# Early-fusion block on 8 cores: a new order of all steps, text loaded first, bias parts made in place, small products in two column tiles

## The diff under test

- SCHEDULE is new from end to end; the parts that stand ahead of the first score and at the end are shown. All four text tiles load first; the projections of tile 1 (proj_k.1, proj_v.1, proj_q.1) and the turns of tiles 2 and 3 stand ahead of score.0 and the transposition of the first weights (turn_w.0) behind score.14, where turn_w.0 stood ahead of proj_k.1.
- The bias is loaded as the same row on three partitions, and ScalarE and VectorE make its high, middle and low parts there in four steps; the store and the load of the parts are gone. `ones3` and `bias_rows` have 128 rows, of which 125 are zero.
- k, v and q of the last tile (37 rows) are one step into one bank, in two column tiles; so are the token product (37 rows) and the last tile of `down` (64 rows), each half of the columns in a column tile of its own.
- The clears of the stacks are float32 and of their own semaphores; two steps of two warming matmuls (`warm.2.0`, `warm.2.1`) stand in the list.

```diff
 SCHEDULE = """
-load_text.0 load_w_a.0 load_temps.0 load_bias_a load_text.1 load_w_a.1 load_bias_columns load_raw.0
-load_w_a.2 load_temps.1 prime_exp a_stats.0 a_mean.0 a_eps.0 a_rstd.0 a_norm.0 first_bias.0>0 turn_x.0>1
-a_stats.1 first_bias.1>2 move_normed.0 a_mean.1 a_eps.1 proj_k.0 a_rstd.1 split_bias proj_v.0 scale_k.0
-a_norm.1 clear_q w_max.0 turn_x.1>0 take_v.0 first_bias.2>1 high.0 store_kv w_scale.0 w_inverse.0 proj_q.0
-move_normed.1 store_bias w_norm_d.0 take_q.0 rest_d.0 w_abs.0 middle.0 w_floor.0 low_d.0 load_k0 load_v0_a
-w_add_d.0 load_bias_rows w_take_d.0 load_text.2 load_temps.2 w_quant_d.0 store_q.0 load_text.3 turn_w.0>0
-store_parts.0 load_tok.0 move_w.0 proj_k.1>1 load_patches a_stats.2 load_tok.1 a_mean.2 load_maps a_eps.2
-proj_v.1>0 scale_k.1 a_rstd.2 a_norm.2 a_stats.3 load_q.0 take_v.1 turn_x.2>1 a_mean.3 proj_q.1>2 load_raw.1
-a_eps.3 move_normed.2 a_rstd.3 high.1 load_raw.2 load_temps.4 a_norm.3 score.0 take_q.1 rest_d.1 score.1
...
-h_quant_d.4 move_h.3.0 store_out.1 move_h.3.1 h_turn.4.0>0 down.3>1 move_h.4.0 down.4>0 final.3 store_out.3
+load_text.0 load_w_a.0 load_text.1 load_bias_a load_temps.0 load_w_a.1 load_text.3 clear_first load_w_a.2 load_text.2
+prime_exp load_temps.1 a_stats.0 load_raw.0 a_mean.0 a_eps.0 warm.2.0>0 a_rstd.0 warm.2.1>1 clear_q bias_high
+a_stats.1 first_bias.1>0 a_mean.1 a_norm.0 first_bias.0>1 a_eps.1 clear_stacks turn_x.0>2 first_bias.2>3 move_normed.0
+proj_k.0 a_stats.3 a_mean.3 a_eps.3 proj_v.0 scale_k.0 a_stats.2 a_mean.2 a_eps.2 bias_rest proj_q.0 take_v.0
+a_rstd.1 store_kv bias_middle a_rstd.3 take_q.0 a_norm.1 high.0 bias_low turn_x.1>0 move_normed.1 a_norm.3
+proj_k.1>0 rest_d.0 a_rstd.2 w_max.0 middle.0 proj_v.1>1 scale_k.1 low.0 load_k0 w_scale.0 load_v0_a w_inverse.0
+load_temps.2 w_norm_d.0 proj_q.1>0 load_temps.4 take_v.1 a_norm.2 high.1 store_q.0 w_abs.0 rest.1 store_parts.0
+turn_x.3>1 load_raw.1 take_q.1 turn_x.2>2 w_floor.0 load_feed.4 middle.1 store_q.1 w_add.0 move_normed.2 move_normed.3
+score.0 score.1 max.0 low.1 load_q.0 score.2 exp.0 max.1 w_take.0 store_parts.1 score.3 exp.1 max.2 load_temps.3
...
+final.2 h_turn.4.0>0 store_out.2 down.3>1 move_h.4.0 down.4>0 final.3 store_out.3 final.4 store_out.4
 """
...
-            queue.dma_start(bkvq[:, :], bkvq_in).then_inc(b_at, 16)
+            queue.dma_start(bkvq[:, :], bkvq_in.rearrange("o c -> (o c)").partition_broadcast(3)).then_inc(b_at, 16)
...
-            queue.wait_ge(const_set, 5)
+            queue.wait_ge(first_cleared, 1)
...
-            def load_bias_columns():
-                sp.dma_start(b_cols[:, :], bkvq_in.rearrange("o (p c) -> (o p) c", p=P)).then_inc(b_cols_at, 16)
-
-            def store_bias():
-                sp.wait_ge(b_split, 4)
-                sp.dma_start(bias_s.rearrange("x (p c) -> p x c", p=P), b_parts[:, :, :]).then_inc(b_stored, 16)
-
-            def load_bias_rows():
-                sp.wait_ge(b_stored, 16)
-                sp.dma_start(b3[:, :], bias_s).then_inc(b3_at, 16)
...
-            pool.memset(ones3[:, :], 1.0).then_inc(const_set, 1)
-
-            pool.memset(x_home[:, 0:k0_cols + heads[0] * HALF], 0.0).then_inc(const_set, 1)
+            pool.memset(b3[:, :], 0.0).then_inc(const_set, 1)
...
+            pool.memset(ones3[:, :], 0.0).then_inc(const_set, 1)
+            pool.wait_ge(const_set, 8)
+            pool.memset(ones3[0:3, :], 1.0).then_inc(const_set, 1)
+            pool.wait_ge(const_set, 9)
+
+            def clear_first():
+
+                pool.memset(x_home[:, 0:k0_cols + heads[0] * HALF], 0.0).then_inc(first_cleared, 1)
...
+            def bias_high():
+                act.wait_ge(b_at, 16)
+                act.wait_ge(const_set, 4)
+                copy(b3[0:3, :], bkvq[:, :]).then_inc(b_split, 1)
+
+            def bias_middle():
+                act.wait_ge(b_split, 2)
+                copy(b3[0:3, :], b_rest[:, :]).then_inc(b_split, 1)
...
+            def warm(count, index):
+
+                b, n = bank_of("warm", count, index)
+                ready(pe, emptied[b], n)
+                for _ in range(count):
+                    mm = pe.matmul(bank(b, P, 0, P), ident[:, :], ident[:, :], start=True, stop=True)
+                mm.then_inc(warmed, 1)
...
-                        pe.wait_ge(b3_at, 16)
+                        pe.wait_ge(b_split, 4)
...
+            def project_late():
+
+
+                m = projected[LATE].rows
+                b = bank_free("proj_k", LATE)
+                pe.wait_ge(b_split, 4)
+                xb, xn = bank_of("turn_x", LATE)
+                pe.wait_ge(emptied[xb], xn + 1)
+                for o, n, sides in ((0, D, (0, D)), (D, P, (2 * D, 2 * D + P))):
+                    for side, c0 in enumerate(sides):
+                        pe.matmul(bank(b, m, o, o + n, P // 2 * side), ones3[:, 0:m], b3[:, c0:c0 + n],
+                                  start=True, stop=False)
+                    for a in range(DC):
+                        for side, c0 in enumerate(sides):
+                            mm = pe.matmul(bank(b, m, o, o + n, P // 2 * side), a_xt[:, LATE % 2, a, 0:m],
+                                           wkvq[:, a, c0:c0 + n], start=False, stop=(a == DC - 1))
+                mm.then_inc(filled[b], 1)
...
                 for kc in range(KC_IN):
-                    mm = pe.matmul(bank(b, N_TOK, 0, D), xt_tok[:, kc, :], wt_tok[:, kc, :], start=(kc == 0),
-                                   stop=(kc == KC_IN - 1))
+
+                    for side in range(2):
+                        mm = pe.matmul(bank(b, N_TOK, 0, P, P // 2 * side), xt_tok[:, kc, :],
+                                       wt_tok[:, kc, P * side:P * (side + 1)], start=(kc == 0), stop=(kc == KC_IN - 1))
                 mm.then_inc(filled[b], 1)
...
+                sides = 2 if k == LATE else 1
+                n = D // sides
                 for a, (k0, k1) in enumerate(FF_PIECES):
-                    mm = pe.matmul(bank(b, m, 0, D), c_ht[0:k1 - k0, k % 2, a, 0:m], wd_t[0:k1 - k0, a, :],
-                                   start=(a == 0), stop=(a == FC - 1))
+                    for side in range(sides):
+                        mm = pe.matmul(bank(b, m, 0, n, P // 2 * side), c_ht[0:k1 - k0, k % 2, a, 0:m],
+                                       wd_t[0:k1 - k0, a, n * side:n * (side + 1)], start=(a == 0), stop=(a == FC - 1))
...
+            def bias_rest():
+                dve.wait_ge(b_split, 1)
+                dve.wait_ge(const_set, 9)
+                dve.scalar_tensor_tensor(b_rest[:, :], b3[0:3, :], part_of[:, 0:1], bkvq[:, :], ALU.mult, ALU.add)\
+                    .then_inc(b_split, 1)
+
+            def bias_low():
+                dve.wait_ge(b_split, 3)
+                dve.scalar_tensor_tensor(b3[0:3, :], b3[0:3, :], part_of[:, 1:2], b_rest[:, :], ALU.mult, ALU.add)\
+                    .then_inc(b_split, 1)
```

More of the change, by code:

```diff
@@ L75 @@
[L75 to L79, removed]
@@ L85 @@
[L85 to L89, removed]
@@ L90 @@
[L90 to L104, removed]
@@ new lines @@
+load_tok.0 proj_k.2>6 exp.2 load_patches max.3 w_quant.0 load_tok.1 w_max.1 exp.3 load_maps w_scale.1 score.4
+scale_k.2 load_raw.2 w_inverse.1 score.5 load_q.1 max.4 proj_v.2>6 max.5 exp.4 proj_k.3>7 w_norm_d.1 exp.5
+load_v.1 score.6 w_abs.1 scale_k.3 proj_v.3>7 take_v.2 max.6 high.2 w_floor.1 exp.6 proj_q.2>6 rest_d.2 take_v.3
+w_add_d.1 middle.2 load_k.1 turn_q.0>7 high.3 low_d.2 score.7 move_q.0 w_take_d.1 score.8 take_q.2 score.9
+max.7 rest.3 tok_product>6 max.8 store_q.2 exp.7 w_quant.1 store_parts.2 max.9 exp.8 load_raw.3 score.10 add_tokens
@@ new lines @@
+load_raw.4 exp.9 score.11 load_feed.3 a_stats.4 middle.3 turn_q.1>6 load_raw.5 invert.0.0 max.10 scale_q.0.0
+load_feed.1 score.12 move_q.1 max.11 proj_q.3>7 exp.10 a_mean.4 a_eps.4 exp.11 w_max.2 a_rstd.4 score.13 take_q.3
+turn_w.1>6 a_norm.4 store_q.3 max.12 turn_x.4>7 move_w.1 max.13 exp.12 w_scale.2 score.14 low_d.3 exp.13 score.15
+turn_w.0>6 max.14 store_parts.3 move_normed.4 score.16 max.15 load_q.2 proj_k.4>7 exp.14 invert.0.1 max.16
+exp.15 scale_q.0.1 w_inverse.2 exp.16 score.17 scale_k.4 w_norm.2 score.18 load_v.2 max.17 take_v.4 score.19
@@ new lines @@
+max.27 turn_q.2>7 store_sums.0 max.28 scale_q.1.0 score.29 exp.27 w_take.2 max.29 exp.28 score.30 w_max.4 exp.29
+score.31 max.30 load_q.3 move_w.0 w_quant.2 load_q.4 max.31 exp.30 w_scale.4 w_floor.3 exp.31 score.32 w_inverse.4
+score.33 w_add.3 move_q.2 invert.1.1 max.32 score.34 load_v.3 turn_w.2>6 max.33 exp.32 scale_q.1.1 max.34 exp.33
+score.35 w_take.3 w_inverse.5 weigh.1.0.0>7 exp.34 max.35 move_w.2 load_k.3 weigh.1.0.1 exp.35 w_norm_d.4 weigh.1.0.2
+w_norm.5 w_abs.4 score.36 score.37 max.36 score.38 w_quant.3 weigh.1.0.3 load_attn.0 max.37 exp.36 weigh.1.0.4
@@ new lines @@
+max.38 weigh.1.1.0>6 exp.37 score.39 w_floor.4 exp.38 max.39 score.40 w_add.4 weigh.1.1.1 move_sums.1.0 max.40
```

(36 more changed lines are left out.)

132 lines of the change are left out of this document (64 added, 68 removed).

## The computation

```
h = concat([cls, patches @ W.T + b] + pos, txt)                 # 549 x 256
n = layernorm(h); k, v, q = n @ Wk + bk, n @ Wv + bv, n @ Wq + bq
k, v, q reshaped (not transposed) to 16 heads of 16 x 549
attn = softmax(k^T v * temperature)                             # 549 x 549 per head
h = h + (q @ attn) reshaped back to 549 x 256
h = h + down( silu(gate(n2)) * up(n2) ),  n2 = layernorm(h)     # 704 wide
# each of the three feed-forward products quantises both of its operands to FP4 in blocks of 16
```

## Where the time went without the edit

| | before |
|---|---|
| times, us | 166.04 median (164.98, 166.04, 167.63) |
| profiled execution, us | 166.86 |
| span of its slowest core (7) | 165.1 us; other cores 157.4 to 163.0 |
| TensorE busy | 141.5 us, 86% |
| VectorE busy | 125.8 us, 76% |
| ScalarE busy | 97.1 us, 59% |
| GpSimd busy | 73.5 us, 45% |
| maxima of score units (L1221) | 73 x 717 ns, 49.6 us busy |
| exponentials of score units (L839) | 73 x 721 ns, 51.8 us busy, and 15.0 us for the 73 sums |
| token product (L985) | 12 matmuls, 2.8 us busy |
| loads x_home<-kv_scratch (keys, values of the first group) | issued by SyncE at 19.43 us (two) and by ScalarE at 19.97 and 20.36 us; 2.9 to 3.0 us from issue to landing |
| mean granted TensorE clock, core 7 | 0.917 of full speed |

### One profiled run, no edit

The page is one execution under the profiler, slowest core; times in us unless marked ns, Lnnn a source line. Parts: engine busy times, 40 slices in busy tenths (PEclk is TensorE's granted clock), DMA queues, the critical chain, the costliest instruction groups (busy, mean ns, idle before and its releaser), DMA issues.

```text
span 165.1 us, 2874 instructions; the slowest of 8 cores (157.4 to 165.1 us)
## 1 busy us (share of the span) xinstructions
PE 141.5 (86%) x897; PEld 76.2 (46%) x897; DVE 125.8 (76%) x257; ACT 97.1 (59%) x249; POOL 73.5 (45%) x88
## 2 busy tenths in 40 slices
PE   6897019999999388999989999899999989879792
PEld 6663015565556122234334444444455656647671
DVE  1219993269999979989899779968967999898611
ACT  1203301468956389999999999997824463431310
POOL 7399301120479555713852768144374645033000
PEclk9999555589999959999997899879999999999999
DMA  5812079959961347001244220110011000000110
GB/s 111 247 48 65 6 177 254 290 163 325 230 159 62 81 115 175 1 26 31 57 124 118 54 55 0 38 34 0 0 38 38 18 2 0 0 4 25 48 36 27
DMA packets 15223, 13.54 MB, mean 82 GB/s; under 512 B 3321, under 2 KB 13592, under 8 KB 15209
## 3 DMA queue, kind: packets, MB, share of 16 engines
q1 hardware_dynamic: 14263, 12.48, 28.6%
q10 hardware_dynamic: 946, 0.90, 2.3%
HBM read 9.72 MB, written 3.64 MB: 81 GB/s over the span
## 4 chain that ended last, share of the span: by engine, by line
DVE 18%; PE 14%; issue 7%; ACT 5%; SPq 3%; DMA 3%; POOL 2%; DVEq 0%; ACTq 0%; POOLq 0%
PE ps L1124 5%; PE ps L1097 4%; DVE neg_max L1221 3%; SPq L511 3%; ACT probs L839 3%; PE ps L1056 2%; DVE h_small L1154 2%; PE ps L1070 2%; DVE temp_home L1264 2%; DMA k_stack<-split_scratch 2%; ACT steps_home L904 1%; DVE scaled_home L1174 1%; DMA split_scratch<-kv_parts 1%; DVE scaled_home L432 1%; DVE x_home L1150 1%
## 5 line engine op out<-in xcount | busy, mean ns | idle before, releaser
L1221 DVE TENSOR_REDUCE neg_max<-ps 128x1 f32<-128x549 f32 x73 | 49.6, 717 | 8.8 <-PE ps L1056 8.6
L839 ACT ACTIVATE probs<-ps,neg_max 128x549 f32<-128x549 f32 x73 | 51.8, 721 | 7.2 <-DVE neg_max L1221 6.7
L1056 PE MATMUL ps<-v_stack,k_stack 128*128 128x275 bf16 (+3 forms) x132 | 24.0, 305 | 3.7 <-ACT probs L839 3.4
L1070 PE MATMUL ps<-probs,q_scaled 128*32 128x275 f32 (+5 forms) x340 | 26.5, 396 | 0.0
L1097 PE MATMUL ps<-w_gate_up_t,x_home 128*128 128x352 f32 (+2 forms) x80 | 25.0, 485 | 1.1 <-issue 0.8
L966 PE MATMUL ps<-kvq_w_home,a_normed_t 128*128 128x256 f32 (+1 forms) x60 | 21.1, 488 | 0.0
L1056 PEld LDWEIGHTS ps<-v_stack,k_stack 128*128 128x128 bf16 (+1 forms) x132 | 8.3, 103 | 23.2 <-ACT probs L839 17.6
L1097 PEld LDWEIGHTS ps<-w_gate_up_t,x_home 128*128 128x128 f32 (+2 forms) x80 | 12.6, 180 | 9.4 <-issue 3.4
L839 ACT ACTIVATION_READ_ACCUMULATOR probs<-ps,neg_max 128x1 f32 x73 | 15.0, 206 | 0.0
L689 POOL TENSOR_TENSOR rstd<-var_eps,minus_half 128x1 f32<-128x1 f32 (+3 forms) x10 | 6.7, 665 | 18.6 <-DVE var_eps L1146 18.6
L904 ACT ACTIVATE steps_home<-scaled_home 128x704 f32<-128x704 f32 (+2 forms) x11 | 8.4, 763 | 10.8 <-DVE scaled_home L432 9.5
(11 more groups left out here) (105 smaller groups left out, 222.9 us busy)
## 6 DMA issues: line engine op xcount, KB each, us to landing
split_scratch<-kv_parts SPq DMA_DIRECT2D x4, 384.0 KB, 3.9
w_raw<-w_rows_dram SPq DMA_DIRECT2D x4, 352.0 KB, 7.2
k_stack<-split_scratch SPq DMA_DIRECT2D x18, 68.6 KB, 3.0
v_stack<-split_scratch SPq DMA_DIRECT2D x18, 68.6 KB, 2.7
h_rows<-txt_dram SPq DMA_DIRECT2D x7, 128.0 KB, 4.5
kvq_w_home<-wkvq_dram ACTq DMA_DIRECT2D x3, 256.0 KB, 6.4
tok_w_home<-tok_wt_dram SPq DMA_DIRECT2D x2, 384.0 KB, 6.0
w_raw<-down_rows_dram SPq DMA_DIRECT2D x2, 352.0 KB, 4.7
```

The source lines that it names most:

```text
L839: act.activation(pt[:, g % PROBS, :], unit_scores(g), ACT.Exp, bias=negmax[:, qi % 2, n:n + 1], accum_out=zsum[:, qi % 2, n:n + 1]).then_i ...
L1056: mm = pe.matmul(bank(2 * slot + f, rows, o, o + s1 - s0, base), weights, columns, start=True, stop=True)
L1070: mm = pe.matmul(bank(b, 32, 0, s1 - s0, 32 * e), qs[lo:lo + k, s, c, j, :], pt[lo:lo + k, slot_of(qi, u), s0:s1], start=(c == 0), stop=(c ...
L1221: dve.tensor_reduce(negmax[:, qi % 2, n:n + 1], unit_scores(g), AX_X, ALU.max, negate=True)\
```

## Measured

Faster: a run takes 6.5% less time than it did.

The kernel with the change takes 155.17 us (median), against 166.83 us for the kernel before, run beside it: a ratio of 0.935, 95% interval 0.923 to 0.948, so about 11 us less. Each of the two medians is over four executions, one of them in a slower state of the chip (163.6 and 175.05 us), which the ratio leaves out.

What follows compares the result with a forecast made beforehand. TensorE's order ahead of the scores and full ScalarE and TensorE within them were taken as the bounds. Head 8.5, end 1.6, smaller products 0.5, less 3, gave 7.6 us: 158.4 us, 154.0 to 164.0 in 8 of 10 cases.

Steps and rivals of the forecast that it cites:

- turn_w.0 idle for 7.75 us: Ahead of the scores: TensorE's order holds tile 1's projections behind this stall until 24.05 us, so the first score starts at 32.50 us.
- gave no wait of its own: Ahead of the scores: the bias parts' round trip through DRAM ended ahead of proj_k.1, so removing it was given no gain.
- the 8.5 us: Ahead of the scores: tile 1's work fills TensorE's idle stretch; the first score comes 8.5 us earlier, at about 24 us.
- the longer clears on GpSimd: In the no-gain case: a cost, of no stated size, set against the 1.6 us at the end.
- Handed on to the end almost whole: In the scores: ScalarE busy 19.72 and TensorE 18.81 of 20 us, so an earlier start reaches the end nearly undiminished.
- 3 us off for later quantisation and for the clock: In the scores: weights quantised later compete with maxima on VectorE, and the clock can fall around 20 us; 3 us lost.
- 0.5 us for smaller products: In the scores: last tile's projections and token product save TensorE about 3 us, counted as 0.5 us since ScalarE is as full.
- The strongest way to no gain: Ahead of score.14 or the feed-forward: stacks, weights' quantisation or DMA queue arrive as late as before; time about 165 us.
- priced at 1.6 us: At the end: the last tile's down product, 2.1 + 1.2 us, halves in two column tiles; 1.6 us, all on the path.

## Review

### Why the prediction was right, and where it was not

The words used here: the head is all ahead of the first exponential of a score, the stage of the scores goes from the first to the last exponential, and the end follows. turn_w.0 is TensorE's transposition of the first feed-forward weights.

- **Main cause: the scores start earlier.** The first exponential stood at 31.4 us on the median core and stands at 23.5 us: 7.9 us, of about 11 us measured in all (166.83 to 155.17 us). On the slowest core of each profile the head gave 7.4 us (34.6 to 27.2). It took two things together: an order in which TensorE's and VectorE's steps on the first weights no longer stand ahead of the work for the first score and the text loads early, and the parts of the bias made in place instead of going through DRAM. With all of the new code under the old order the first exponential stood at 28.7 us (161.32 us, 0.969 of the kernel before); with the new order and the rest of the new code, but the bias parts by way of DRAM, it stood at 31.5 us (163.14 us, 0.989 of the kernel before on that chip).
- **What made the early start possible was mis-told.** The prediction put all of it down to the order: turn_w.0 idle for 7.75 us ahead of the projections of tile 1. It said of the bias parts' way through DRAM that it "gave no wait of its own". That is so in the kernel before, where it ended under cover of the other wait, but it was the next wait in line: with that way put back under the new order, TensorE stood 9.19 us for 4.5 KB. This is the step that failed: a transfer was judged by its wait in the old order and not by when it ends. Its store and load were issued at 14.25 and 20.27 us on core 7 before, so its rows could not be there by 14.75 us, when the new order wants them.
- **What bounds the early start was mis-told as well, and the 8.5 us are in part luck.** The prediction had the first score wait for the keys and values by way of DRAM, at about 24 us, and took 8.5 us from one core, the slowest, whose first score stood at 32.50 us. That core's first score came at 21.4 us, 11.1 us earlier: the loads of the keys are issued from 14.2 us there, 5.2 us earlier than before, and TensorE waits last for the normed tiles 2 and 3 (2.00 and 0.84 us) and not for keys. Over the cores the median first score went from 29.8 to 21.4 us, 8.4 us, and between the slowest cores from 32.5 to 25.2 us. That 8.4 us is near 8.5 us is chance: the start that was too late by 2.6 us met a core that started 2.7 us later than the median one. Of the 8.4 us the first exponential keeps 7.9 us.
- **turn_w.0's stall was one wait of a chain.** Moving turn_w.0 alone, under the old order and with the new code, took 1.0 us off the head. VectorE's steps on the same weights stood ahead of the statistics of tile 2, and TensorE then waited 3.36 us there. The time grew from 161.32 to 162.61 us, as the new place of turn_w.0 cost 3.5 us of waiting in the scores. With VectorE's steps moved and all text loaded first, too, the first exponential stood at 23.1 us. The idle time ahead of a step tells what that step waits for, not what stands behind it.
- **A part that was taken for a cost: the clears.** The prediction counted "the longer clears on GpSimd" against the change. The clears of the two stacks became shorter, from 3.75 and 3.90 us to 2.05 and 1.93 us, by going from bf16 to float32; two small clears came in (0.73 us for the bias rows, 0.20 us for the ones). Under the new order, the clears as bf16 again cost 3.2 us at the head and about 2 us of time (157.25 us). Under the old order the new code alone brought the first exponential from 31.4 to 28.7 us. The runs do not divide these 2.7 us, but the traces show one way: before, on core 7, operations of VectorE ended only with the bf16 clears (2.14 us for a normalisation that takes 0.4 us elsewhere, 2.92 us for a 44-element scaling of 0.17 us).
- **"Handed on to the end almost whole": right for this order.** The stage of the scores took 80.8 us before and 81.6 us after, so 7.1 of 7.9 us reached its end. I had taken 3 us off for later quantisation and for the clock, against 0.5 us for smaller products; together that came to 0.8 us lost where I counted 2.5. How the 0.8 us divide isn't shown. It isn't automatic that the lead is kept: with the head freed by hand under the old order the first exponential was as early as after, and the kernel took 161.29 us (0.979 of the kernel before), since the scores took 84.0 to 87.9 us. 3.5 us of that are one wait of my own placing, and 0.5 to 3.7 us a wait for the load of the next heads' queries. The strongest way to no gain, a lead that turns into a wait for what comes as late as before, was thus the right one to fear; under the new order it is not met.
- **The end.** The last down product in two column tiles was priced at 1.6 us and is worth 1.1 us (47.9 us on all cores with it whole, 46.8 us with it tiled). Half the columns doesn't mean half the time: 3.3 us of busy time became 2.1. Another 1.1 us came from the new order of the last steps, for which the prediction had no term (49.0 us before, 47.9 us with the tiles under the old order, 46.8 us with both).
- **The sum.** Forecast: 8.5 + 1.6 + 0.5 - 3 = 7.6 us. Measured on median cores: 7.9 - 0.8 + 2.2 = 9.3 us. The slowest cores, 165.1 and 153.4 us, differ by 11.7 us (7.4 + 2.1 + 2.2): before, the slowest core lay 3.2 us behind the median at the head and 0.7 us in the scores; after, 3.7 us behind at the head but 2.2 us ahead in the scores. So the gain was forecast 4.1 us too small: on the median core the head and the down product gave 1.1 us less than forecast, the score stage and the order at the end 2.8 us more, and the slowest core gained 2.4 us beyond the median one, which no term stood for. The time was forecast 3.2 us too high, 0.8 us less than that, as the forecast started from 166.04 us and the kernel before had 166.83 us in the comparison.

### What to carry to other kernels

When a step that stalls is to be moved out of the way, list all that the steps behind it need and when each would be there if nothing stood ahead; the latest of these times, not the wait that the profile shows, limits what the move can win. Small values that go through DRAM on the way to a product are worth making in place when the order is tightened, even where they show no wait. Read the start and the end of the dominant stage on every core, since a gain of 1 us at a fixed place shows there when medians of the whole kernel can't tell it.

### What the runs showed of the hardware

- GpSimd's clears took nearly the same time by element for both types: 4392 bf16 elements in 3.75 us, 2304 float32 elements in 2.05 us, 0.85 and 0.89 ns each. So clearing these stacks as float32 words took about half the time. The Trainium skill, "VectorE: DVE Perf Modes", section "Zero memsets can be issued as uint32 (trn2)", states that a memset takes one cycle per element whatever its type; the section is about VectorE's memsets, and the rows here show near the same time by element on GpSimd.
- While GpSimd cleared, some operations of VectorE did not end before the clear did: a 128x256 normalisation from 7.41 us to 11.15 us beside a clear from 7.24 to 10.99 us. Core 0's late head after has this in it: its normalisation of tile 0, by its row from 7.18 us, took 2.23 us beside a clear whose row begins at 7.25 us (starts on GpSimd are rough), TensorE stood 1.90 us for it, and its 12 projection records then took 5.49 us at a granted clock of 0.50 (1.2 GHz), against 2.86 us at 1.00 on core 1, where the same operation was over at 7.33 us. The Trainium skill, "SBUF — State Buffer", section "Who interferes with whom", calls the port pair that VectorE and GpSimd share an exclusive lock for a whole instruction and names tensor_scalar among the operations that can ask for it; the rows agree. VectorE's product out of PSUM beside the same clears (0.42 us) was not held.
- A store and a load of 4.5 KB through DRAM took 3.9 us and about 5 us: issued at 13.20 us, loaded again from 17.12 us, there at 22.27 us.
- Two pairs of warming matmuls ahead of the first normed tile kept the clock of the work behind it: with them TensorE was busy from 5.00 to 9.40 us without a gap on core 1, and the 12 projection records behind took 2.86 us at a granted clock of 1.00; without them it stood 0.87 us ahead of the first turn on core 0, and the same 12 records took 4.54 us at 0.63 (4.28 to 5.49 us over the cores). The time of the whole did not change with it.
- A store of 4.5 KB from 128 partitions issued right behind a store of 256 KB went with a later landing of the large one: from the large store to the load that waits for it 3.3 to 6.7 us in the two kernels that do this, 2.2 to 2.5 us in the kernel after, without the small one. Why is not shown.
